# Where the first batch's feed-forward input is turned and multiplied: between the two phases, or inside the first phase's tail

## The diff under test

The transposes of batch 0's tiles and the product P of batch 0 move from the head of the feed-forward phase into the tail of the attention phase, as ring uses `("x", t)` and `("p", 0)` of the last batch; P is kept in a tile of its own, `p_first`. In the tail, `weigh(..., 1)` moves behind the first two output tiles and the spread of the denominators, and the turned tiles stand among the output products. A gelu on ScalarE stands ahead of the tail's copies (its output is overwritten). The lo halves of the feed-forward weights, one per slot from slot 5 on, become one, three and three at the ends of slots 5, 8 and 11, and `spread_out` in the last batch stands half a slot later where no product precedes it. In the feed-forward phase the code for batch 0's tiles and product goes away, with 27 idle transposes beside it, and the preparation of batch 1 is turned and normalised one inner tile later.

```diff
@@ -60,7 +60,8 @@
         self.u1_raw = sb("u1_raw", [P, NK, R])
         self.v2_raw = sb("v2_raw", [P, D])
         self.xn = sb("xn_first", [P, NT, D])
-        self.spare = sb("spare", [P, 2, D])
+
+        self.p_first = sb("p_first", [P, 2, S], F32R)
         self.vc = sb("vc", [P, 2, NT, D])
         self.ident = sb("ident", [P, P])
         self.ones_row = sb("ones_row", [1, P])
...
@@ -141,6 +142,7 @@
         ff_chunks += [(1, kept.u2[:, :, c * NT:(c + 1) * NT, :], kept.u2_raw[:, c * NT:(c + 1) * NT, :]) for c in range(NF // NT)]
         ff_chunks += [(2, kept.u1, kept.u1_raw[:, :, :]), (3, kept.v2, kept.v2_raw[:, :])]
         FF_SLOT = 4
+        FF_SPLIT_IN = {2 * UNITS - 1: (0, 1), 3 * UNITS - 1: (1, 4), 4 * UNITS - 1: (4, 7)}
         score_ps = ctx.enter_context(nc.psum_tensor("score_ps", [P, HG, S], FP32))
         RING = 3
...
@@ -294,7 +296,7 @@
                             if key == after:
                                 events += [("claim", ("m", g)), ("end", ("m", g))]
             if kind == "last":
-                for key in [("t", SLOTS, j) for j in range(TURNS)] + [("m", NG)]:
+                for key in [("t", SLOTS, j) for j in range(TURNS)] + [("m", NG)] + keys("x") + [("p", 0)]:
                     events += [("claim", key), ("end", key)]
             return events
...
@@ -633,7 +635,7 @@
                 odd = b % 2 if odd is None else odd
                 def empty(g, u, half):
-                    if half == 0 and u == 1 and spreads_after(kind, g, u) is None and not (kind == "first" and g == 0):
+                    if half == (1 if kind == "last" else 0) and u == 1 and spreads_after(kind, g, u) is None and not (kind == "first" and g == 0):
                         spread_out(b, kind, g, b * NG + g)
                     for name, n in ends(kind, g, u, half):
                         if name in "qkQK":
...
@@ -672,10 +674,17 @@
                 turned_out(B - 1, "last", SLOTS, j)
             for n in range(SLOTS - FF_SLOT, len(ff_chunks)):
                 ff_hi(n)
+
+            nc.scalar.activation(kept.p_first[:, 0, 0:P], ident[:, :], ACT.Gelu_apprx_tanh)
             spread_out(B - 1, "last", NG, B * NG)
             for t in range(NT):
                 act.wait_ge(attn_scaled, B * NG + t)
                 nc.scalar.activation(attnT[:, 0, NG - 1, t * P:(t + 1) * P], attn[:, t * P:(t + 1) * P], ACT.Copy).then_inc(attn_rounded, 1)
+            act.wait_ge(ff_split, len(ff_chunks))
+            for t in range(NT):
+                token_hi(B - 1, "last", "x", t)
+            act.wait_ge(*is_ready(B - 1, "last", ("p", 0)))
+            nc.scalar.activation(kept.p_first[:, 0, :], bank("last", ("p", 0))[:, :], ACT.Copy).then_inc(rounded, 1)
         @block.vector
         def _(dve):
...
@@ -803,8 +812,9 @@
                                                     ALU.subtract, ALU.mult).then_inc(bv_split, 1)
                     if g == 0 and kind != "last" and u == 2:
                         mean_and_variance(b + 1)
-                    if kind == "last" and slot > FF_SLOT:
-                        ff_lo(slot - FF_SLOT - 1)
+                    if kind == "last" and slot in FF_SPLIT_IN:
+                        for i in range(*FF_SPLIT_IN[slot]):
+                            ff_lo(i)
                     if g == 3 and kind == "last" and u == 2:
                         dve.wait_ge(xa_loaded, 16 * NT)
                         for t in range(NT):
...
@@ -838,8 +848,13 @@
                                             attnT[:, 0, NG - 1, cols].bitcast(FP32), ALU.subtract).then_inc(attn_ready, 1)
             for t in range(NT):
+                token_lo(B - 1, "last", "x", t)
+            for t in range(NT):
                 dve.wait_ge(tail_ready, t + 1)
                 out_tile(B - 1, t, score_ps[:, t, :], tail_left)
+            dve.wait_ge(rounded, split(B - 1, "last", ("p", 0)) + 1)
+            nc.vector.tensor_tensor(kept.p_first[:, 1, :], bank("last", ("p", 0))[:, :], kept.p_first[:, 0, :].bitcast(FP32),
+                                    ALU.subtract).then_inc(leaves("last", ("p", 0)), 1)
         @block.tensor
         def _(pe):
...
                 if name in "vV":
                     return [(cxT[:, i, k, cols], wvT[:, j, k, :]) for i, j, k in terms]
+                if name == "p":
+                    return [(kept.u1[:, i, k, :], xnT[:, j, k, :]) for i, j, k in terms]
                 if name == "bo":
                     return [(bv_rep[:, i, k, :], woT[:, j, k, :]) for i, j, k in terms]
                 return [(attnT[:, i, k, cols], woT[:, j, k, :]) for i, j, k in terms]
...
+                    if key == ("p", 0):
+                        pe.wait_ge(ff_split, len(ff_chunks))
+                        wait_left(b, kind, keys("x"), key)
                     if key == ("o", 0):
...
-                    of = (vc[:, half, t, :] if name == "c" else xbuf[:, t, :])[:, k * P:(k + 1) * P]
+                    of = (vc[:, half, t, :] if name == "c" else kept.xn[:, t, :] if kind == "last" else xbuf[:, t, :])[:, k * P:(k + 1) * P]
                     done = nc.tensor.transpose(ps[:, k * P:(k + 1) * P], of, ident[:, :])
                 if end == NK:
                     done.then_inc(ready[bank_of(kind, key)], 1)
...
@@ -1079,20 +1099,24 @@
             pe.wait_ge(exp_done, B * SLOTS * HG)
             for j in range(TURNS):
                 turn(b, kind, SLOTS, j)
-            weigh(B * NG - 1, 1, half)
             pe.wait_ge(attn_ready, B * NG - 1)
             for t in range(2):
                 output_part(t, range(NG - 1))
             spread_denominators(b, kind, NG, B * NG)
+            weigh(B * NG - 1, 1, half)
             wait_left(b, kind, [("t", SLOTS, j) for j in range(TURNS)])
             weigh(B * NG - 1, 2, half).then_inc(av_done, 1)
+            for t in range(NT - 1):
+                tokens(b, kind, ("x", t), half, 0, NK)
             for t in range(2, NT):
                 output_part(t, range(NG - 1))
+            tokens(b, kind, ("x", NT - 1), half, 0, NK)
             for t in range(NT):
                 pe.wait_ge(attn_ready, B * NG + t)
                 output_part(t, [NG - 1]).then_inc(tail_ready, 1)
+            whole(b, kind, ("p", 0))
 def ffn_phase(nc, kept, x1_dram, out):
...
-        FIRST = [("x", t) for t in range(NT)] + ["p"]
         STEP = [("x", t) for t in range(NT)] + ["p"] + [("o", t) for t in range(NT)]
         LAST = [("o", t) for t in range(NT)]
         def use(j, key):
-            if j is None:
-                return FIRST.index(key)
-            return len(FIRST) + j * len(STEP) + (LAST if j == B - 1 else STEP).index(key)
+            return j * len(STEP) + (LAST if j == B - 1 else STEP).index(key)
         def bank(j, key):
             return gen_ps[use(j, key) % GENS]
         def splits(j, t):
-            return t if j is None else (j + 1) * (NT + 1) + t
-
-
-
-        PREPARED = {1: ((0, 1), (0, 6), (0, 8), (0, 13)), 2: ((0, 10), (1, 0), (1, 4), (1, 9))}
+            return j * (NT + 1) + t
+
+        def product_of(j, i):
+            return kept.p_first[:, i, :] if j == 0 else pT[:, j % 2, i, :]
+
+
+
+        PREPARED = {1: ((0, 1), (0, 7), (0, 9), (0, 13)), 2: ((0, 10), (1, 0), (1, 4), (1, 9))}
         PREPARED.update({b: ((b - 2, 7), (b - 2, 12), (b - 1, 3), (b - 1, 9)) for b in range(3, B)})
         STATS, NORM, TURN, PRODUCT = range(4)
...
@@ -1246,11 +1270,8 @@
             def p_hi(j):
                 act.wait_ge(gen_ready, use(j, "p") + 1)
-                nc.scalar.activation(pT[:, 0 if j is None else (j + 1) % 2, 0, :], bank(j, "p")[:, :], ACT.Copy).then_inc(rounded, 1)
-
-            for t in range(NT):
-                tile_hi(None, t)
-            p_hi(None)
+                nc.scalar.activation(product_of(j + 1, 0), bank(j, "p")[:, :], ACT.Copy).then_inc(rounded, 1)
+
             for j in range(B):
                 tiles = j * NF
                 last = j == B - 1
...
-                buf = 0 if j is None else (j + 1) % 2
                 dve.wait_ge(rounded, splits(j, NT) + 1)
-                minus(pT[:, buf, 1, :], bank(j, "p")[:, :], pT[:, buf, 0, :]).then_inc(evacuated, 1)
+                minus(product_of(j + 1, 1), bank(j, "p")[:, :], product_of(j + 1, 0)).then_inc(evacuated, 1)
             def norm_stats(b, t):
                 dve.wait_ge(*is_loaded(b))
@@ -1316,9 +1336,6 @@
                 dve.wait_ge(y_ready, (j + 1) * 16)
                 nc.vector.tensor_tensor(result[:, t, :], bank(j, ("o", t))[:, :], y[:, t, :], ALU.add).then_inc(evacuated, 1)
-            for t in range(NT):
-                tile_lo(None, t)
-            p_lo(None)
             for j in range(B):
                 tiles = j * NF
                 last = j == B - 1
...
-            def idle(n):
-
-                for _ in range(n):
-                    nc.tensor.transpose(h_ps[BANKS - 1][:, 0:P], ident[:, :], ident[:, :])
-
             def tile(j, t):
                 ps = claim(j, ("x", t))
-                if j is not None:
```

(15 more changed lines are left out.)

## The program it belongs to

```python
x = x + xattn(layernorm(x), ctx, ctx, Wq, bq, Wk, bk, Wv, bv, Wo, bo)   # 16 heads, causal softmax
x = x + ffn(layernorm(x), U1, V1, b1, U2, V2, b2)

def ffn(x, U1, V1, b1, U2, V2, b2):
    P = x @ U1                      # 512 -> 128
    H = gelu(P @ V1 + b1)           # 128 -> 2048, tanh form
    Q = H @ U2                      # 2048 -> 128
    return Q @ V2 + b2              # 128 -> 512
```

## The kernel as it stood

| what | before |
|---|---|
| time, median of 3 runs | 974.07 us |
| the profiled execution, time and span | 975.31 us, 973.5 us |
| TensorE matmul busy (PE) | 910.6 us, 94% |
| VectorE (DVE) | 689.3 us, 71% |
| ScalarE (ACT) | 642.2 us, 66% |
| GpSimd (POOL) | 374.5 us, 38% |
| mean granted TensorE clock | 0.993 |
| DMA moved | 142.43 MB, mean 146 GB/s |

### Profiler output for the unedited kernel

How to read it: one execution, slowest core, us unless ns; L and a number is a source line. 1 busy time by engine, 2 the same in 40 slices (tenths; PEclk the granted TensorE clock), 3 DMA queues, 4 the chain that set the end, 5 groups by cost and what they waited for, 6 DMA issues and landing times. The chain is left out here.

```text
span 973.5 us, 20498 instructions
## 1 busy us (share of the span) xinstructions
PE 910.6 (94%) x7205; PEld 694.7 (71%) x7205; DVE 689.3 (71%) x1880; ACT 642.2 (66%) x1683; POOL 374.5 (38%) x680
## 2 busy tenths in 40 slices
PE   5999999998999999999899999997798999999998
PEld 5777776776776777677677767775576777787776
DVE  5667677878768777777886787777847766677654
ACT  5567766666765777676677666765546776776765
POOL 1234544466445556445655455654501001110000
PEclk9999999999999999999999999998999999999999
DMA  8233584485466469457646844784853555674544
GB/s 292 73 101 78 145 214 120 121 205 141 132 161 167 131 149 227 126 120 168 163 128 146 209 120 129 159 235 129 175 175 85 158 106 135 120 173 106 107 97 124
DMA packets 86826, 142.43 MB, mean 146 GB/s; under 512 B 22466, under 2 KB 31170, under 8 KB 86596
## 3 DMA queue, kind: packets, MB, share of 16 engines
q1 hardware_dynamic: 60868, 92.86, 34.1%
q0 software_dynamic: 25856, 48.27, 23.1%
HBM read 65.55 MB, written 16.78 MB: 85 GB/s over the span
## 5 line engine op out<-in xcount | busy, mean ns | idle before, releaser
L523 POOL DMA_DIRECT2D turned<-halfway x544 | 268.1, 503 | 100.3 <-DVE halfway L720 82.4
L729 DVE CUSTOM_DVE_ANT_0 score_ps<-score_ps,causal_add 128x128 f32<-128x128 f32 (+3 forms) x512 | 232.4, 521 | 55.1 <-PE score_ps L981 54.3
L591 ACT ACTIVATE probs_wide<-score_ps,shift 128x512 f32<-128x512 f32 (+1 forms) x256 | 160.4, 646 | 77.7 <-DVE shift L729 77.7
L591 ACT ACTIVATE probs_last<-score_ps,shift 128x256 f32<-128x256 f32 (+1 forms) x256 | 104.5, 430 | 55.4 <-DVE shift L729 55.4
L720 DVE STREAM_TRANSPOSE halfway<-probs_wide 128x512 f32<-128x512 f32 (+1 forms) x256 | 140.1, 604 | 0.2 <-ACT probs_wide L591 0.2
L1282 DVE TENSOR_TENSOR hT<-gelu,hT 128x512 fp32r<-128x512 f32 x128 | 88.0, 690 | 69.9 <-ACT hT L1269 69.8
L1262 ACT ACTIVATE gelu<-psf,b1c 128x512 f32<-128x512 f32 x128 | 88.3, 690 | 48.8 <-PE psf L1403 45.1
L981 PE MATMUL score_ps<-k,q 32*128 32x512 f32 (+3 forms) x1024 | 96.6, 469 | 25.5 <-ACT probs_wide L591 18.0
L1412 PE MATMUL psf<-hT,wkT 128*128 128x512 f32 x384 | 108.6, 399 | 2.3 <-DVE hT L1282 1.8
L1403 PE MATMUL psf<-pT,wqT 128*128 128x512 f32 x384 | 109.4, 401 | 0.0
L892 PE MATMUL ring<-xnT,wqT 128*128 128x512 f32 x384 | 104.0, 407 | 0.0
(11 more groups left out here) (127 smaller groups left out, 1474.3 us busy)
## 6 DMA issues: line engine op xcount, KB each, us to landing
turned<-halfway POOLq DMA_DIRECT2D x288, 64.0 KB, 2.4
turned<-halfway SPq DMA_DIRECT2D x224, 64.0 KB, 2.7
turned<-halfway SPq DMA_DIRECT2D x256, 48.0 KB, 2.4
turned<-halfway POOLq DMA_DIRECT2D x256, 48.0 KB, 2.1
xbuf<-in_x_dram SPq DMA_DIRECT2D x8, 1024.0 KB, 6.4
vc<-in_ctx_dram SPq DMA_DIRECT2D x8, 1024.0 KB, 8.3
xres<-x_scratch SPq DMA_DIRECT2D x8, 1024.0 KB, 8.7
xres<-in_x_dram POOLq DMA_DIRECT2D x8, 1024.0 KB, 12.2
```

Source lines behind the costliest of these rows:

```text
L523: pool.dma_start(arrived(u, i, j), turned_block(u, i, j)).then_inc(exchanged_pool[u], 16)
L591: done = nc.scalar.activation(probs[u][:, h, c0:c1], score_ps[:, h, c0:c1], ACT.Exp, scale=-1.0, bias=shift[:, par, h, i:i + 1], accum_out ...
L729: done = nc.vector.tensor_tensor_reduce(out=score_ps[:, h, c0:c1], in0=score_ps[:, h, c0:c1], in1=causal_add[:, S - (c1 - c0):S], scale=1. ...
```

## Forecast, written ahead of the run

The prediction took TensorE to bound the kernel on both sides of the join, itself a serial chain of 10.2 us. Its terms, 5.2 - 1.5 + 0.5, made about 4.2 us faster: 969.9 us, between 966.3 and 973.6.

## Timing with the edit

The edit hardly moved the run time (+0.46%).

| what | before | after |
|---|---|---|
| time, median of 8 runs each | 973.96 us | 977.17 us |
| ratio, with its 95% interval | | 1.0046 (1.0026 to 1.0065) |
| the profiled execution, time and span | 975.31 us, 973.5 us | 976.92 us, 975.1 us |
| TensorE matmul busy (PE) | 910.6 us | 906.5 us |
| granted clock, mean | 0.993 | 0.991 |

The account below looks back on a forecast made before the run.

Parts of the forecast that it names:

- What bounds the kernel at the join: Between last attention product and first feed-forward inner product: a serial chain of 10.2 us, TensorE bounding both sides.
- The tail grows by at most 5.1 us: Attention's tail: transposes (2.0) and P (3.1) add at most 5.1 us, a 1.89 us wait is filled; ends by 716.7.
- The first inner product starts near 718.5: Start of the feed-forward phase: first inner product near 718.5 us instead of 723.69, 5.2 us earlier.
- P's rounding and the block change: Between the tail's end and the first inner product: rounding on ScalarE and VectorE plus block change, estimated 2 us.
- 1.5 us given back in the preparation of batch 1: Head of the feed-forward phase: its loads start about 3 us later with the block, losing 1.5 us of the gain.
- The later place of batch 1's turned tiles: Feed-forward phase: batch 1's tiles needed one inner tile later, which returns 1.4 us of a later block start.
- The regrouped low halves are worth 0.5 us: Last batch's slots: regrouped low halves leave slots where VectorE feeds the exchange, an estimated gain of 0.5 us.
- The way to a slower kernel: Feed-forward start: batch 1's tile 20 us behind a later block, half clock; 974.07 + 1.6 + 1.65 = 977.3 us; slower: 0.08.

## Looking back

### Why the prediction was wrong

The prediction said 969.9 us, between 966.3 and 973.6, with a chance of 0.78 of a faster kernel. The change made it slower: 977.17 us against 973.96, ratio 1.0046 (1.0026 to 1.0065).

**The main cause.** The first inner product of the feed-forward phase does start 6.4 us earlier, but batch 1's preparation doesn't come forward with it, and TensorE stands before it after ten inner tiles. From the first inner product to batch 1's own product P the kernel before took 22.4 us and the changed kernel 30.5, which is 8.0 us more; all that lies behind takes 227.3 us in both. In these two profiles that is a net loss of 1.6 us, with a kernel before that was 1.4 us above its median; in a second profile of the changed kernel the first inner product came 5.1 us earlier and the same 8.0 us were lost behind it. The largest part is an order on GpSimd: it waits for the bias fill of y, and issues the accumulating transfer, ahead of batch 1's rstd. Before, the fill landed at 727.3 us and the statistics were ready at 732.9, so that wait was hidden. After, the statistics were ready at 728.3 and the fill landed at 731.1. With the rstd alone put ahead of that wait the kernel took 973.9 us instead of 977.2, the stretch from the first inner product to the end fell from 257.8 to 253.5 us, and TensorE's wait before batch 1's first turned tile fell from 4.3 to 0.8 us. The second cause is ahead of the join: the reordered slots of the last batch left TensorE a wait of 5.2 us for the DMA exchange, instead of 1.1, and 1.9 us of half clock behind it. With that order put back alone the kernel took 974.9 us, and with both put right 969.8.

**What bounds the kernel at the join** (a serial chain of turning, product and rounding, 10.2 us): right. It went away; 1.7 us are left between the tail's last product and the first inner one.

**The tail grows by at most 5.1 us and gives back a wait of 1.9, so TensorE's last attention work ends at 716.7 at most:** it ended at 715.6 us. The wait of 1.89 for the unit-1 probabilities went away. A new one came in front of it.

**The first inner product starts near 718.5, 5.2 us earlier:** it started at 717.3, 6.4 us earlier, and 5.1 us earlier in the second profile of the changed kernel. This step held. P's rounding and the block change, put at an estimated 2 us, took 1.7.

**1.5 us given back in the preparation of batch 1: this is the step that failed.** It measured 8.0 us. The prediction read GpSimd's wait for the y fill until 727.3 us, but did not ask what GpSimd does behind that wait: it is in the queue ahead of the rstd that TensorE needs. It took the fill as fixed to the block's start, which was about right (it landed 12.2 us behind the first row of the block before, 13.8 after), while the statistics behind it were ready 4.6 us earlier. Of the 8.0 us, 5.6 are idle time of TensorE (8.56 us against 2.99; the 8.56 are 1.05 for an hT that VectorE held up while it waited for batch 1's tokens, 4.27 and 0.63 for normalised tiles, 2.61 before P) and 2.5 are longer busy time, as TensorE's clock fell behind the wait of 4.3 us: a mean of 0.78 over 735 to 745 us, three products in 1.48 to 1.63 us instead of 0.86, that is, at the level of 1.2 instead of 2.4 GHz. In "TensorE: Matmul & The Clock Gate", Part 1 (The HAM clock gate), the Trainium skill says that the throttled state is the default and activity releases it; by that rule the idle time and the half clock after it belong together, and the trace agrees (1.00 through the same stretch when the wait was filled with transposes). With that filling the kernel took 975.8 us, because the clock fell behind the next wait instead.

**The later place of batch 1's turned tiles** (counted by the prediction among the reasons for a small loss): worth little. Put back alone, the wait before the first turned tile grew from 4.3 to 5.7 us, the wait before P fell from 2.6 to 1.2, the stretch from the first inner product to the end from 257.8 to 257.1, and the kernel took 976.0 us, against 977.2 and, in a repeat, 976.4 for the changed kernel.

**The regrouped low halves are worth 0.5 us:** together with the moved copy for the spread they cost time instead. They left room where VectorE feeds the exchange: from the third group's last scores to the fourth's TensorE took 17.5 us instead of 20.6. (The scores stood 4.7 us earlier in the profile, 684.2 against 688.9; the other 1.6 us are the clock of that execution, 1.00 over 655 to 670 us and not 0.89, and a second profile of the same kernel doesn't have them.) But the exchange was then issued 6.9 us behind the start of 2 MB of loads instead of 9.9, and took 12.2 us from its issue to the weighing instead of 8.2. TensorE waited 5.2 us for it instead of 1.1, and the clock was 0.66 over 690 to 700 us behind that wait. With the low halves and the spread's copy put back together, the wait was 0.9 us, the clock stayed at 1.00 from the weighing to the first inner product, and the kernel took 974.9 us: the two edits together had cost 1.5 to 2.3 us, by the two medians of the changed kernel (977.2 and 976.4). Put back on top of the early rstd they gave 4.1 us (973.9 to 969.8). They were not tried apart, so the low halves alone have no measured value, and that the loads are what held the exchange up is read from the profiles and was not tried. In "DMA: Bandwidth & Descriptors", section Issuing engines are not separate DMA queues, the Trainium skill says that transfers started by different engines run on the same 16 DMA engines and interleave. The trace agrees: GpSimd's nine transfers of that exchange, which are on another queue than the loads, landed after a median of 4.5 us instead of 2.4.

**Two losses that add.** With the early rstd and the old order of the last batch together, the kernel took 969.76 us, ratio to the kernel before 0.9951 (0.9934 to 0.9968), with its first inner product at 712.9 us and 253.5 us behind it. That is the forecast number, but not by the forecast way: the first inner product was 10.8 us earlier in that profile (9.1 counted from the scores of the last batch's second group, at 646 to 648 us), and 3.7 us were given back behind it, 2.1 in batch 1's preparation and 1.6 of half clock after it.

**The way to a slower kernel** that the prediction gave 0.08 (batch 1's tile keeps its 20 us behind the block's start, and the start runs at half clock, 977.3 us) named the right stretch. Its number is near the measured one by luck: the tile came 16.6 us behind the first inner product, 1.2 us earlier than before and not later, and the loss grew behind it, by the clock and by the wait of 2.6 us before P.

### What to carry to other kernels

Work taken out of the head of a phase is worth only as much as the next thing that the phase waits for comes forward too. Before such a move, follow each of the first needs of the phase back through the queue of the engine that makes it: a wait that is hidden today and stands ahead of the needed instruction (here a 1 MB fill ahead of four numbers per partition) becomes the limit as soon as the rest is faster. Likewise, when a stage is brought forward towards a bulk load, look at what its transfers will then share the DMA engines with.

### What the runs showed that was not expected

The clock's fall moves rather than goes away. With the 4.3 us wait filled, the mean clock was 1.00 in 735 to 745 us and then 0.89 in 745 to 760; with the early rstd it fell only behind the 2.6 us wait before P (0.87 in 735 to 745). In the kernel before, a wait of 1.2 us at that place left it at 1.00. But the changed kernel kept 1.00 behind the same 2.6 us wait in both its profiles, some 6 us after a stretch at half clock. About 1.6 us was lost that way in four of the kernels (filled wait, early rstd, old order, and the last two together): the stretch behind P was 228.9 to 229.0 us instead of 227.3.

One and the same code up to the join gave a first inner product at 712.9 us in the profile with an exchange wait of 2.2 us, and at 717.2 to 718.6 in the four with 5.0 to 6.3. Besides that wait, a stretch at half clock is there or not from one execution to the next, at some 1.6 us each: over 10 to 45 us the clock was 0.95 in five of the eight profiles and 1.00 in three, over 655 to 670 us 0.89 in five and 1.00 in three. A single profile of this kernel can't be used to rank versions by their span: one profiled execution took 971.8 us where the ten of its kernel had a median of 976.0. A row that stands ahead of the edits tells what was there before. The stretch from the first inner product to the end was 257.8 us in both profiles of the changed kernel, whose spans were 975.1 and 976.4 us.
